# Expert loop: the first product computed with the weights as the stationary operand, the bias added inside Gelu

### Which function is being tuned?

```python
E, K, D, H, DOUT = 8, 2, 256, 512, 256
xn = (x - mu) * jax.lax.rsqrt(var + EPS) * gamma + beta
logits = jnp.einsum('bsd,de->bse', xn, Wr) + br
top_vals, top_idx = jax.lax.top_k(logits, K)
w = jax.nn.softmax(top_vals, axis=-1)
w_full = jnp.einsum('bsk,bske->bse', w, jax.nn.one_hot(top_idx, E, dtype=w.dtype))
for e in range(E):
    h = jax.nn.gelu(jnp.einsum('bsd,dh->bsh', xn, W1[e]) + b1[e], approximate=False)
    y_e = jnp.einsum('bsh,hd->bsd', h, W2[e]) + b2[e]
    y = y + y_e * w_full[..., e, None]
```

### Which lines change?

The first product is computed turned: blocks of the weights are the stationary operand and the turned rows the moving one, so the hidden rows come out with the hidden index on the partitions, as the second product wants them. VectorE copies the expert's first weights (128 x 1,024 floats) and its bias to one of two fixed buffers for every tile. Gelu reads PSUM and adds the bias, in four instructions. The four transposes, their copy and VectorE's bias addition go, and TensorE and ScalarE run one tile less ahead. The bias sum ahead of the loop is computed turned too, by 64 matmuls with one moving column each and one transpose.

```diff
--- before.py
+++ after.py
@@ -147,7 +147,7 @@
             run(layer1_phase, keep)
             run(layer2_phase, keep)
         run(general_phase, t_in, keep)
-        for name, n in (("we1", EXPERTS * KD * HID), ("we2", EXPERTS * HB * D), ("be1", EXPERTS * HID),
+        for name, n in (("we1", EXPERTS * KD * HID), ("we2", EXPERTS * HB * D), ("be1", EXPERTS * HB),
                         ("be2", EXPERTS * D), ("cols", 4 * KD), ("betab", KD * P), ("ends", EXPERTS)):
             keep[name] = sb(ctx, name, [P, n], F32)
         keep["we1"] = keep["we1"][:].rearrange("p (e k h) -> p e k h", e=EXPERTS, k=KD)
@@ -1287,6 +1287,7 @@
     wr = sb("wr", [P, KD, EXPERTS])
     g2, b2 = sb("mix_g2", [P, D]), sb("mix_b2", [P, D])
     br = sb("br", [P, EXPERTS])
+    b1_rows = sb("b1_rows", [EXPERTS * HB, P])
     rows = sb("vec_rows", [NV, P])
     cols, betab = keep["cols"], keep["betab"]
     G1, B1, GAMMA, BETA = VEC
@@ -1397,8 +1398,7 @@
             for e in range(EXPERTS):
                 sp.dma_start(we1[:, e], kb(t_in["ffn_W1"][e])).then_inc(m_ew, 16)
                 sp.dma_start(we2[:, e], kb(t_in["ffn_W2"][e])).then_inc(m_ew, 16)
-            sp.dma_start(be1[:], t_in["ffn_b1"].rearrange("e h -> (e h)").unsqueeze(0).to_broadcast([P, EXPERTS * HID]))\
-              .then_inc(m_ew, 16)
+            sp.dma_start(b1_rows[:], t_in["ffn_b1"].rearrange("e (h p) -> (e h) p", p=P)).then_inc(m_ew, 16)
             sp.dma_start(be2[:], t_in["ffn_b2"].rearrange("e h -> (e h)").unsqueeze(0).to_broadcast([P, EXPERTS * D]))\
               .then_inc(m_ew, 16)
             sp.wait_ge(m_filled, 32)
@@ -1698,12 +1698,12 @@
 
             pe.wait_ge(m_ew, 16 * (2 * EXPERTS + 2))
             pe.wait_ge(ln[1]["done"], SUPERS)
+            nc.tensor.transpose(bank[1][:, 0:EXPERTS * HB], b1_rows[:], ident[0:EXPERTS * HB, 0:EXPERTS * HB])
             for e in range(EXPERTS):
-                if e >= 2:
-                    pe.wait_ge(m_bias, e - 1)
-                for k in range(KD):
-                    last = nc.tensor.matmul(bank[e % 2][:], betab[:, k, :], we1[:, e, k, :],
-                                            start=(k == 0), stop=(k == KD - 1))
+                for h in range(HB):
+                    for k in range(KD):
+                        last = nc.tensor.matmul(bank[0][:, e * HB + h:e * HB + h + 1], we1[:, e, k, h * P:(h + 1) * P],
+                                                cols[:, BETA + k:BETA + k + 1], start=(k == 0), stop=(k == KD - 1))
                 last.then_inc(m_beta, 1)
 
         @block.vector
@@ -1899,11 +1899,11 @@
             residual(SUPERS - 1)
             route(SUPERS - 1)
             enter(SUPERS - 1)
-            for e in range(EXPERTS):
-                dve.wait_ge(m_beta, e + 1)
-                nc.vector.tensor_tensor(be1[:, e * HID:(e + 1) * HID], bank[e % 2][:], be1[:, e * HID:(e + 1) * HID],
-                                        ALU.add).then_inc(m_bias, 1)
-            dve.wait_ge(m_bias, EXPERTS)
+            dve.wait_ge(m_beta, EXPERTS)
+            nc.vector.tensor_copy(be1[:], bank[1][:, 0:EXPERTS * HB]).then_inc(m_bias, 1)
+            dve.wait_ge(m_bias, 1)
+            nc.vector.tensor_tensor(be1[:], bank[0][:, 0:EXPERTS * HB], be1[:], ALU.add).then_inc(m_bias, 1)
+            dve.wait_ge(m_bias, 2)
 
 
 def expert_phase(nc, sem, mem, d, keep, out):
@@ -1931,10 +1931,11 @@
     weight = [sb(f"weight{i}", [P, 1]) for i in range(RING)]
     rows = [sb(f"rows{i}", [P, D]) for i in range(RING)]
     rows_t = [sb(f"rows_t{i}", [P, KD * P]) for i in range(2)]
-    hid, hid_act, hid_t = ([sb(f"{n}{i}", [P, HID]) for i in range(2)] for n in ("hid", "hid_act", "hid_t"))
+    hid_t = [sb(f"hid_t{i}", [P, HID]) for i in range(2)]
+    w1_now, b1_now = [sb(f"w1_now{i}", [P, KD * HID]) for i in range(2)], [sb(f"b1_now{i}", [P, HB]) for i in range(2)]
     yb, yw = sb("yb", [P, D]), [sb(f"yw{i}", [P, D]) for i in range(RING)]
     ps = lambda n: mem.enter_context(nc.psum_tensor(n, [P, 512], F32))
-    p_rows, p_hid, p_hidt, p_y = ([ps(f"{n}{i}") for i in range(2)] for n in ("p_rows", "p_hid", "p_hidt", "p_y"))
+    p_rows, p_hid, p_y = ([ps(f"{n}{i}") for i in range(2)] for n in ("p_rows", "p_hid", "p_y"))
 
     y_const, y_plan = sem("y_const"), sem("y_plan")
     y_ents = [sem(f"y_ents{i}") for i in range(RING)]
@@ -1942,8 +1943,8 @@
     y_added = [sem(f"y_added{i}", pool_dma=True) for i in range(RING)]
     y_clear = sem("y_clear")
     y_source = sem("y_source")
-    y_tr, y_rowst, y_hid, y_biased, y_gelu, y_htr, y_hidt, y_out, y_yb, y_yw = (sem(f"y_{k}") for k in (
-        "tr", "rowst", "hid", "biased", "gelu", "htr", "hidt", "out", "yb", "yw"))
+    y_tr, y_rowst, y_w1, y_hid, y_gelu, y_out, y_yb, y_yw = (sem(f"y_{k}") for k in (
+        "tr", "rowst", "w1", "hid", "gelu", "out", "yb", "yw"))
     PLAN = 24
 
     def wait(eng, signal, value):
@@ -2042,27 +2043,21 @@
             def expert(i):
                 return pe.value_load(expert_i[0:1, bass.ds(i, 1)], min_val=0, max_val=EXPERTS - 1)
 
-            def up(q, r, e):
+            def up(q, r):
                 b = r % 2
                 pe.wait_ge(y_rowst, q * RING + (r + 1))
-                wait(pe, y_biased, q * RING + (r - 1))
-                for k in range(KD):
-                    last = nc.tensor.matmul(p_hid[b][:], rows_t[b][:, k * P:(k + 1) * P],
-                                            we1[:, bass.ds(e, 1), k, :].rearrange("p o h -> p (o h)"),
-                                            start=(k == 0), stop=(k == KD - 1))
+                pe.wait_ge(y_w1, q * 2 * RING + (2 * r + 2))
+                wait(pe, y_gelu, q * RING + (r - 1))
+                for h in range(HB):
+                    for k in range(KD):
+                        last = nc.tensor.matmul(p_hid[b][:, h * P:(h + 1) * P],
+                                                w1_now[b][:, k * HID + h * P:k * HID + (h + 1) * P],
+                                                rows_t[b][:, k * P:(k + 1) * P], start=(k == 0), stop=(k == KD - 1))
                 last.then_inc(y_hid, 1)
 
-            def turn_hidden(q, r):
+            def down(q, r, e):
                 b = r % 2
                 pe.wait_ge(y_gelu, q * RING + (r + 1))
-                wait(pe, y_hidt, q * RING + (r - 1))
-                for h in range(HB):
-                    last = nc.tensor.transpose(p_hidt[b][:, h * P:(h + 1) * P], hid_act[b][:, h * P:(h + 1) * P], ident[:])
-                last.then_inc(y_htr, 1)
-
-            def down(q, r, e):
-                b = r % 2
-                pe.wait_ge(y_hidt, q * RING + (r + 1))
                 wait(pe, y_yb, q * RING + (r - 1))
                 for h in range(HB):
                     last = nc.tensor.matmul(p_y[b][:, 0:D], hid_t[b][:, h * P:(h + 1) * P],
@@ -2075,20 +2070,15 @@
 
             def step(q, r, last=None):
                 i = q * RING + r
-                if inside(i, last, 3):
-                    turn_rows(*later(q, r, 3))
                 if inside(i, last, 2):
-                    up(*later(q, r, 2), expert(i + 2))
+                    turn_rows(*later(q, r, 2))
                 if inside(i, last, 1):
-                    turn_hidden(*later(q, r, 1))
+                    up(*later(q, r, 1))
                 down(q, r, expert(i))
             pe.wait_ge(y_plan, PLAN)
             turn_rows(0, 0)
             turn_rows(0, 1)
-            up(0, 0, expert(0))
-            turn_rows(0, 2)
-            up(0, 1, expert(1))
-            turn_hidden(0, 0)
+            up(0, 0)
             over_tiles(pe, step)
 
         @block.scalar
@@ -2101,32 +2091,25 @@
 
             def gelu(q, r):
                 b = r % 2
-                act.wait_ge(y_biased, q * RING + (r + 1))
-                wait(act, y_htr, q * RING + (r - 1))
-                nc.scalar.activation(hid_act[b][:], hid[b][:], ACT.Gelu).then_inc(y_gelu, 1)
-
-            def copy_hidden(q, r):
-                b = r % 2
-                act.wait_ge(y_htr, q * RING + (r + 1))
+                act.wait_ge(y_hid, q * RING + (r + 1))
                 wait(act, y_out, q * RING + (r - 1))
-                nc.scalar.activation(hid_t[b][:], p_hidt[b][:], ACT.Copy).then_inc(y_hidt, 1)
+                for h in range(HB):
+                    last = nc.scalar.activation(hid_t[b][:, h * P:(h + 1) * P], p_hid[b][:, h * P:(h + 1) * P], ACT.Gelu,
+                                                bias=b1_now[b][:, h:h + 1])
+                last.then_inc(y_gelu, 1)
 
             def later(q, r, n):
                 return q + (r + n) // RING, (r + n) % RING
 
             def step(q, r, last=None):
-                if inside(q, last, 3):
-                    copy_rows(*later(q, r, 3))
+                if inside(q, last, 2):
+                    copy_rows(*later(q, r, 2))
                 if inside(q, last, 1):
-                    copy_hidden(*later(q, r, 1))
-                if inside(q, last, 2):
-                    gelu(*later(q, r, 2))
```

(19 more changed lines are left out.)

### What does the profiler show before the change?

The page is one execution under the profiler, slowest core; times in us unless marked ns, Lnnn a source line. Parts: engine busy times, 40 slices in busy tenths (PEclk is TensorE's granted clock), DMA queues, the critical chain, the costliest instruction groups (busy, mean ns, idle before and its releaser), DMA issues. The chain is left out here.

```text
span 2814.7 us, 55478 instructions
## 1 busy us (share of the span) xinstructions
PE 2499.8 (89%) x17601; PEld 2033.9 (72%) x17602; DVE 1456.9 (52%) x3341; ACT 820.0 (29%) x1647; POOL 503.2 (18%) x450
## 2 busy tenths in 40 slices
PE   1777799999999999799999994899899855999997
PEld 1444599999999999699999992555556533666665
DVE  5444678778888788211111113567666443444443
ACT  1333454555545555000000000122222222333332
POOL 3222000000000000000000001002222343666664
PEclk9999899999999999899999996899999877999998
DMA  4333012121111121132333326212221201444443
GB/s 153 114 105 86 29 66 73 68 77 71 68 72 70 72 75 68 67 106 92 104 97 99 106 91 224 76 53 66 66 66 40 66 27 31 64 64 64 64 64 45
DMA packets 168118, 218.74 MB, mean 78 GB/s; under 512 B 30773, under 2 KB 145597, under 8 KB 167559
## 3 DMA queue, kind: packets, MB, share of 16 engines
q1 hardware_dynamic: 140068, 176.12, 19.4%
q0 software_dynamic: 28000, 42.03, 7.7%
HBM read 123.48 MB, written 94.62 MB: 77 GB/s over the span
## 5 line engine op out<-in xcount | busy, mean ns | idle before, releaser
L838 PE MATMUL ph<-yh,counts 128*128 128x258 f16 x2401 | 584.2, 280 | 0.0
L839 PE MATMUL pl<-yl,counts 128*128 128x256 f16 x2401 | 568.2, 273 | 0.0
L1064 PE MATMUL h_ph<-y2h,whole 128*128 128x256 f16 x2401 | 526.3, 273 | 8.1 <-DMA whole<-adj 8.1
L1065 PE MATMUL h_pl<-y2l,whole 128*128 128x256 f16 x2401 | 526.2, 273 | 0.0
L893 ACT ACTIVATE counts<-pc 128x392 fp8e4<-128x392 f32 x784 | 388.4, 496 | 304.5 <-PE pc L828 304.3
L839 PEld LDWEIGHTS pl<-yl,counts 128*128 128x128 fp8e4 x2401 | 366.5, 153 | 0.5 <-issue 0.3
L1064 PEld LDWEIGHTS h_ph<-y2h,whole 128*128 128x128 fp8e4 x2401 | 349.4, 146 | 8.7 <-issue 8.2
L1065 PEld LDWEIGHTS h_pl<-y2l,whole 128*128 128x128 fp8e4 x2401 | 350.1, 146 | 0.5
L838 PEld LDWEIGHTS ph<-yh,counts 128*128 128x128 fp8e4 x2401 | 350.0, 146 | 0.6 <-issue 0.2
L828 PE MATMUL pc<-hot_key,hot_lo 128*128 128x98 f16 x3136 | 271.6, 209 | 14.0 <-DVE hot_key L936 11.3
L1053 POOL DMA_DIRECT2D acc<-h_acc_out x49 | 26.5, 542 | 1397.3 <-DVE h_acc_out L1084 1397.3
(11 more groups left out here) (299 smaller groups left out, 3368.6 us busy)
## 6 DMA issues: line engine op xcount, KB each, us to landing
adj<-counts SPq DMA_DIRECT2D x49, 784.0 KB, 3.3
whole<-adj SPq DMA_DIRECT2D x49, 784.0 KB, 4.6
we<-in_ffn_W SPq DMA_DIRECT2D x16, 512.0 KB, 9.0
xb<-in_x SPq DMA_DIRECT2D x7, 896.0 KB, 5.9
acc<-xr SPq DMA_DIRECT2D x7, 896.0 KB, 8.6
xnt<-xnt_sb SPq DMA_DIRECT2D x14, 448.0 KB, 4.2
xt<-xnt SPq DMA_DIRECT2D x49, 128.0 KB, 2.1
acc_in<-acc SPq DMA_DIRECT2D x49, 128.0 KB, 2.0
```

What stands on the lines that cost most here:

```text
L838: nc.tensor.matmul(ph[b][:, 0:D + 2], counts[b][:, :, hi], yh[:, hi, :], start=(hi == 0), stop=(hi == TILES - 1))
L839: last = nc.tensor.matmul(pl[b][:, 0:D], counts[b][:, :, hi], yl[:, hi, :], start=(hi == 0), stop=(hi == TILES - 1))
L1064: nc.tensor.matmul(ph[b][:, 0:D], whole[b][:, :, h], y2h[:, h, :], start=(h == 0), stop=(h == TILES - 1))
L1065: last = nc.tensor.matmul(pl[b][:, 0:D], whole[b][:, :, h], y2l[:, h, :], start=(h == 0), stop=(h == TILES - 1))
```

### What were the times without the change?

| what | value |
|---|---|
| time, median of 3 runs | 2811.15 us (2809.27 to 2813.03) |
| profiled execution, its own time | 2816.4 us |
| its span | 2814.7 us |
| TensorE busy, whole span | 2499.8 us (89%) |
| expert loop, first product to the last add | about 2360 to 2812 us |
| 2400 to 2780 us: TensorE busy | 378.23 of 380 us, granted clock 1.00 |
| the same: VectorE, ScalarE, GpSimd busy | 169.42, 140.11, 235.91 us |
| VectorE, first bias (L2197), one | 0.691 us |
| TensorE idle ahead of the first gathered rows | 40.8 us |

### What was predicted before the run?

TensorE was taken to bound the expert loop; a tile falling from 4.10 to about 3.73 us over 105 tiles gives likeliest 38 us, less 1 or 2 at the end: 2774 us, range 2763 to 2793.

### Did it help?

Faster: a run takes 1.5% less time than it did.

The kernel takes 2769.76 us (median of 4 runs, 2767.93 to 2770.06) against 2812.09 us for the kernel before: a ratio of 0.9848, 95% interval 0.9831 to 0.9865, or 42 us less. The profiled execution's span is 2767.7 us at a granted clock of 0.94 over the whole span.

A forecast was written before the change was run, and what follows sets the result against it.

The forecast's parts named there:

- TensorE bounds the loop: Expert loop: TensorE was busy 378 of the 380 us between 2400 and 2780, at the full granted clock.
- The sum of a tile: TensorE's tile in the expert loop: 4.10 us falls by 0.25 to 0.43, likeliest 0.37, to about 3.73 us.
- 105 tiles give 38 us: Whole expert loop: the saving per tile over 105 tiles gives 26 to 45 us, likeliest 38.
- GpSimd stays below the new pace: Expert loop: GpSimd's shortest gather and scatter cycle, 0.99 + 0.51 + 1.59 + 0.30 = 3.39 us, against 3.73 us a tile.
- The way to the other side: Expert loop: VectorE's copies or weight loads make a tile 4.3 us or more, kernel about 2832 us; slower given 0.05.
- Short passes that wait for their weight loads: First product on TensorE: short passes wait on weight loads at 0.15 us each, tile 4.3 us or more.
- VectorE's large copies holding up GpSimd's descriptors: Expert loop: VectorE's large copies hold up GpSimd's descriptors, so a tile takes 4.3 us or more.
- the prediction's bound from a smaller copy: VectorE's 1,024-element copy in each tile: at most four times the 0.42 us of a 256-element copy.
- the longer bias sum ahead of the loop is hidden: Ahead of the loop: 128 short passes, perhaps 10 us longer, while TensorE then idles 40 us for the first gathered rows.
- 1 or 2 us of the gain are lost at the end: Kernel's end: the last scatters follow one another at about 4.6 us, losing 1 or 2 us of the gain.

### Why was the prediction right, and what it left out?

The forecast was 2774 us, within 2763 to 2793; the kernel takes 2769.76 us, 42 us or 1.5% less than before. The main cause is that four transposes per tile, 0.43 us of TensorE's stream, are no longer there, in a loop in which TensorE is hardly ever idle; and the change's other order lets TensorE run without stalls at the shorter step. With the transposes and their copy left out of the kernel before, and the rows turned one tile less ahead, every tile took 3.66 us instead of 4.10 and the kernel 2761.20 us against 2815.17. With the transposes put back into the changed kernel, where nobody waits for them, a tile took 4.17 us instead of 3.73 and the kernel 2812.15 us against 2813.85 before (0.9996): the gain was gone.

- That TensorE bounds the loop: right. It was busy 378 of 380 us before and 300 of 300 after, at full granted clock. The removal of VectorE's bias round and ScalarE's second copy is worth nothing that shows by itself: the 4.17 us with the transposes put back are the 4.10 of most tiles before and 0.07 for the short passes.
- The sum of a tile, 4.10 - 0.43 for the turns + 0.06 for short passes, 3.73 us: right to the hundredth, which is in part luck. The short passes were priced from a product with 129 columns per pass at 0.12 us each, by which sixteen would take 1.92 us; the forecast took about the middle of 1.7 to 1.9 us. They took 0.112 each, and sixteen take 1.79 us where four long ones took 1.72. With the long passes, the transposes left out and the order of the change, a tile took 3.66 us.
- That 105 tiles give 38 us: 4 us short, because the step before was taken as 4.10 in all tiles. Ten of 86 were 4.2 to 5.2 us, and the change ended that. In one of the longest the first product starts 1.07 us after the turn of the gathered rows, instead of 0.22. A late gather holds TensorE's sequencer at its wait, and the load of the expert's number into a register, which stands behind that wait, is then exposed. With that load alone moved ahead of the wait, the kernel before took 2808.98 us against 2813.85. The change ends the long steps in two ways at once: its first product needs no such load, since VectorE does it, and its gathers landed at least 2.14 us ahead of the turn between 2400 and 2750 us.
- That GpSimd stays below the new pace because its shortest cycle of gather and scatter is 3.39 us: right for the change, though that cycle was not the shortest. In the kernel before two gathers follow one another by 3.19 us:

```profile
2526.76 0.98 POOL L2012 DMA_INDIRECT moe_rows<-table,moe_source  x1 [0.30 <-DVE moe_yw L2211]
2528.05 1.59 POOL L2019 DMA_INDIRECT out<-moe_yw,moe_target  x1 [0.30 <-issue]
...
2529.95 0.99 POOL L2012 DMA_INDIRECT moe_rows<-table,moe_source  x1 [0.30 <-issue]
```

But the test was of throughput, and the danger was latency. A gather stands in GpSimd's queue behind the scatter of an earlier tile, which waits for that tile's second product and for SyncE's go-ahead that earlier scatters have landed. With the transposes and their copy left out of the kernel before and its order kept, rows gathered two tiles ahead came too late at 3.66 us a tile: the mean step was 3.93 us and the kernel took 2792.41 us, half of the gain. In that run the scatters waited longest for SyncE, 40.7 us in 30 waits over 300 us of the loop. With the register load early as well it took 2776.12 us; with the order of the change, which turns the rows one tile later, 2761.20 us and no long step. The diff shows that order as a by-product of the shorter chain, and the prediction gave it no price: that nothing stalled at 3.73 us was luck as far as the prediction goes. Without that order the time would have been about 2783 us (an estimate: 2776.12 us, since the change needs no register load there, and 105 times 0.07 us for the short passes). That is still inside the range of the forecast, but about 13 of the 42 us would be gone.
- The way to the other side had two parts. Short passes that wait for their weight loads at 0.15 us each did not come: 0.112. VectorE's large copies holding up GpSimd's descriptors: the effect is there, and it is too small. The copy took 0.70 us, where the prediction's bound from a smaller copy was 1.7. These two rows of the changed kernel's timeline show a scatter that starts 0.06 us after a copy and takes 2.09 us:

```profile
2442.97 0.69 DVE L2179 COPY moe_w_now<-we 128x1024 f32 x1 [0.77 <-issue]
...
2443.03 2.09 POOL L2020 DMA_INDIRECT out<-moe_yw,moe_target  x1 [0.30 <-issue]
```

The mean of the scatters rose from 1.58 to 1.82 us; with the copy cut to 4 columns it fell back to 1.58, and the kernel took 2770.52 us, no less. GpSimd's cycle grew from 3.19 to about 0.30 + 1.00 + 0.30 + 1.82 = 3.4 us in the mean, and with 2.09 for a scatter to 3.7, just under the 3.73 us of TensorE. The Trainium skill, page "SBUF — State Buffer", section "Who interferes with whom", says that a VectorE copy in a mode that uses two ports and GpSimd share a pair of ports, and that whichever issues first keeps it for its whole instruction while the other is blocked. The 1.58, 1.82 and 1.58 us agree in direction; the scatter above grew by 0.51 us, less than the 0.63 us that the copy still had to run.
- That the longer bias sum ahead of the loop is hidden: right. Its 128 short passes took 27.5 us at the lower of the two clocks (granted 0.50, that is 1.2 GHz) instead of 16.2. VectorE's plan, which lays out the tiles and which every tile needs, waited for GpSimd in both kernels, as the waits of before and then of after show (engine, tile, line, what it waited for: us in total, times, longest):

```profile
DVE moe_need L2142 <- POOL moe_late_i L2007: 23.1, 1, 23.1
```

```profile
DVE moe_need L2125 <- POOL moe_late_i L2008: 11.4, 1, 11.4
```

Of 23.1 us of slack 11.4 are left.
- That 1 or 2 us of the gain are lost at the end, where the last scatters follow one another slowly: not seen. From the start of the last tile's second product to the end of the kernel it took 20.9 us before and 20.7 after.

### What carries over to other kernels?

When work is taken out of the engine that bounds a loop, divide every wait in the loop into rate and latency: a transfer that is issued n tiles ahead has n steps to land, and each step has just become shorter. Check the look-ahead of each transfer against the new step, not only the busy time of the engine that issues it. Keep register loads and other work of an engine's queue ahead of waits that may come late.

### What did the runs show of the hardware that was not expected?

A float32 product cut into passes of 128 columns, each with a weight load of its own, ran at 0.112 us a pass, and long passes over the same columns at 1.72 / 16 = 0.108 for 128 columns: sixteen short passes with a load each took 4% longer than four long ones.

TensorE's clock did not rise during 27 us of passes with one moving column each, although the records show the engine busy throughout. These are the windows over the bias sum ahead of the loop, before and then after (stretch, its length, busy time of TensorE, its weight loads, VectorE, ScalarE and GpSimd, granted clock, share and GB/s of the DMA engines):

```profile
2297.00:2301.00 4.00, 4.00 (x6) 1.66 (x6) 3.39 (x20) 0.37 (x1) 0.00 (x0) 0.50 0.00 0
2301.00:2313.00 12.00, 12.00 (x28) 5.06 (x26) 5.04 (x9) 8.97 (x14) 8.48 (x9) 0.98 0.02 2
```

```profile
2294.00:2300.00 6.00, 6.00 (x29) 6.00 (x29) 3.33 (x21) 1.33 (x2) 1.06 (x2) 0.50 0.00 0
2300.00:2321.00 21.00, 21.00 (x101) 21.00 (x100) 0.00 (x0) 8.01 (x12) 12.50 (x13) 0.50 0.02 1
```

Before, long passes of 512 columns began at 2297 in the lower level, and from 2301 to 2313 the granted clock is 0.98 in the mean; after, it is 0.50 from the first pass to the last, 0.215 us a pass (27.47 / 128). A busy row of TensorE does not tell which clock it will get.

A register load behind a blocked semaphore wait cost TensorE up to about 1 us (first product 1.30 us after the turn instead of 0.22), and nothing where the sequencer ran ahead. The load itself is the smaller part: between 2400 and 2780 us of the kernel before, its 183 records on TensorE's queue take 0.306 us in the median and 0.297 at least; the rest goes to the register instructions that follow it. The Trainium skill, page "DMA: Bandwidth & Descriptors", section "Latency and other measured facts", gives a tensor load a floor of about 600 ns; the 0.297 us here lie below it, and the measurement decides.

A VectorE copy of 128 x 1,024 floats from SBUF to SBUF took 0.70 us, where a copy of 256 columns out of PSUM takes 0.42.
